# Two-layer block on eight cores: order of the first projections, and where the bias column is summed

**Trace summary.** How to read it: one execution, slowest core, us unless ns; L and a number is a source line. 1 busy time by engine, 2 the same in 40 slices (tenths; PEclk the granted TensorE clock), 3 DMA queues, 4 the chain that set the end, 5 groups by cost and what they waited for, 6 DMA issues and landing times.

```text
span 1738.3 us, 19711 instructions; the slowest of 8 cores (1731.5 to 1738.3 us)
## 1 busy us (share of the span) xinstructions
PE 1644.7 (95%) x7648; PEld 748.6 (43%) x7648; DVE 506.7 (29%) x684; ACT 285.7 (16%) x458; POOL 98.4 (6%) x156
## 2 busy tenths in 40 slices
PE   5585999899999999999999999999999999999996
PEld 3133434444444444444444444444444444444442
DVE  3777687201311131022102212103111310231036
ACT  0467733400010000000000000000000000000035
POOL 2030130000000000000000000000000000000000
PEclk9687999999999999999999999999999999999998
DMA  9936685653253335425443697334443253337234
GB/s 151 195 94 149 140 148 123 147 94 73 49 98 73 73 63 104 76 49 96 74 79 61 102 170 121 73 73 73 88 82 73 49 97 73 73 82 136 73 121 170
DMA packets 24186, 171.32 MB, mean 99 GB/s; under 512 B 4448, under 2 KB 4576, under 8 KB 7328
## 3 DMA queue, kind: packets, MB, share of 16 engines
q0 software_dynamic: 17632, 135.01, 44.4%
q1 hardware_dynamic: 6464, 35.05, 5.7%
HBM read 288.28 MB, written 16.78 MB: 175 GB/s over the span
## 4 chain that ended last, share of the span: by engine, by line
PE 91%; DVE 3%; issue 3%; ACT 2%; DMA 1%; POOL 0%; DVEq 0%; ACTq 0%; SPq 0%; POOLq 0%
PE big L554 56%; PE big L575 28%; PE big L500 1%; PE big L412 1%; PE big L404 1%; DVE s_xs L1171 1%; PE big L423 1%; PE big L478 1%; DMA s_o<-ones 1%; PE big L489 1%; DVE s_dBu L1162 0%; PE big L518 0%; ACT s_z4T L859 0%; ACT s_junk L835 0%; PE big L585 0%
## 5 line engine op out<-in xcount | busy, mean ns | idle before, releaser
L554 PE MATMUL big<-s_z4T,s_gubuf 128*128 128x512 bf16 x4608 | 1007.0, 380 | 5.1 <-ACT s_z4T L859 5.1
L554 PEld LDWEIGHTS big<-s_z4T,s_gubuf 128*128 128x128 bf16 x4608 | 450.9, 98 | 554.7 <-issue 18.9
L575 PE MATMUL big<-s_wdbuf,s_h 128*128 128x512 bf16 x2304 | 502.0, 380 | 0.0
L575 PEld LDWEIGHTS big<-s_wdbuf,s_h 128*128 128x128 bf16 x2304 | 225.8, 98 | 274.8 <-issue 4.4
L1253 DVE TENSOR_TENSOR s_h<-big,s_gs 128x512 bf16<-128x512 f32 x136 | 94.0, 691 | 823.0 <-PE big L554 822.4
L1058 ACT ACTIVATE s_gs<-big 128x512 bf16<-128x512 f32 x133 | 79.4, 597 | 1243.2 <-PE big L554 1243.1
L1278 DVE TENSOR_TENSOR s_facc<-big,s_facc 128x1024 f32<-128x1024 f32 x96 | 117.6, 1225 | 218.2 <-PE big L575 218.2
L1508 POOL DMA_DIRECT2D s_gubuf<-Wgu x80 | 42.6, 533 | 927.1 <-PE big L554 918.2
L1171 DVE TENSOR_TENSOR_SCAN s_xs<-s_dA,s_state,s_dBu 128x512 f32<-128x512 f32 x36 | 47.6, 1322 | 8.1 <-DVE s_dBu L1162 7.2
L818 ACT ACTIVATE s_dA<-big,s_A 128x512 f32<-128x512 f32 x48 | 32.9, 685 | 45.3 <-PE big L478 30.0
L1511 POOL DMA_DIRECT2D s_wdbuf<-Wdn x20 | 10.8, 538 | 462.9 <-PE big L575 439.9
(11 more groups left out here) (179 smaller groups left out, 520.9 us busy)
## 6 DMA issues: line engine op xcount, KB each, us to landing
s_gubuf<-Wgu POOLq DMA_DIRECT2D x80, 1024.0 KB, 9.2
s_wdbuf<-Wdn POOLq DMA_DIRECT2D x20, 2048.0 KB, 15.9
s_xcb<-xTc POOLq DMA_DIRECT2D x16, 512.0 KB, 20.2
s_x2e<-x_stash SPq DMA_DIRECT2D x8, 1024.0 KB, 6.5
out<-s_x2e SPq DMA_DIRECT2D x7, 1024.0 KB, 4.1
x_stash<-s_mrA SPq DMA_DIRECT2D x6, 1024.0 KB, 12.8
s_xtA<-xtok SPq DMA_DIRECT2D x4, 1024.0 KB, 11.3
s_xtB<-xtok SPq DMA_DIRECT2D x4, 1024.0 KB, 7.8
```

What stands on the lines that cost most here:

```text
L554: m = e.matmul(slot[q_of(n)][:, 512 * up:512 * up + 512], gubuf[L % NGR][:, 2048 * up + 128 * kk:2048 * up + 128 * kk + 128], z4T[g][:, 51 ...
L575: m = e.matmul(slot[q_of(n)][:, 512 * b:512 * b + 512], h_sb[g][:, 512 * k + 128 * (tt % 4):512 * k + 128 * (tt % 4) + 128], wdbuf[G % 2][ ...
```

**Timings so far.**

| what | value |
|---|---|
| median of 3 runs | 1742.7 us (1741.48 to 1971.1) |
| the profiled execution: its time, its span on the slowest core | 1739.85 us, 1738.3 us |
| TensorE busy in the span | 1644.7 us (95%) |
| VectorE, ScalarE, GpSimd busy | 506.7, 285.7, 98.4 us |
| TensorE busy in the first ten slices of 43 us, tenths | 5585999899 |
| granted TensorE clock there, tenths | 9687999999 |
| chain that ended last: gate/up L554, down L575 | 56%, 28% |

**Task.**

```python
x = x + layernorm(attn(layernorm(x)))          # x: (4, 2048, 2048)
x = x + layernorm(ffn(layernorm(x)))

def attn(f):                                   # a selective state-space layer
    h = layer_norm(f, ln_w, ln_b) @ in_proj_W.T            # 2048 -> 96
    h = silu(conv1d(h, conv_w, taps=3, padding=1) + conv_b)
    dbc = h @ x_proj_W.T                                   # 96 -> 6 + 16 + 16
    delta = softplus(dbc[..., :6] @ dt_proj_W.T + dt_proj_b) * 0.001
    y = selective_scan(h, delta, A, B=dbc[..., 6:22], C=dbc[..., 22:], D)
    return y @ out_proj_W.T + f
# ffn: shared gate/up/down of width 8192 plus a routed one of 1024, times a router weight
```

**Modification.** The bias column is summed on VectorE (a product, a sum over the 16 feature blocks, and one matmul with a column of ones), between squares of the first chunk. In the first chunk the three pieces of a tile run as sum, squares, product; the pieces for the one halo column come before the last tile, with two of their sums taken on VectorE. The first chunk's bf16 copy of u and its relu move from ScalarE to VectorE. In the first scan, the second chunk's pieces sit one step or more earlier on ScalarE and VectorE, its `dus` stands at step 10 instead of behind the scan, and two of its tile pieces on TensorE go ahead of the scan.

```diff
@@ -406,6 +409,7 @@
             m.then_inc(p_ip, 1)
         def ip_s(c, q):
+            e.wait_ge(d_x[c % 2][q], 16 * (c // 2 + 1))
             if q == 0 and c:
                 e.wait_ge(a_t1, c)
             for k in range(4 * q, 4 * q + 4):
@@ -436,7 +440,10 @@
             return pb[3] if c < 2 else pb[7]
         def xproj(c):
-            e.wait_ge(a_ubf, c + 1)
+            if c == 0:
+                e.wait_ge(v_ubf, 1)
+            else:
+                e.wait_ge(a_ubf, c)
             if c == 1 or c == 3:
                 e.wait_ge(a_Bp, c)
             elif c == 2:
@@ -449,7 +456,10 @@
         def sel_b(c):
             e.wait_ge(a_ab, c + 1)
-            e.wait_ge(a_rl, c + 1)
+            if c == 0:
+                e.wait_ge(v_rl, 1)
+            else:
+                e.wait_ge(a_rl, c)
             e.matmul(cb(c)[:, :], selBbf[:], dbc_bf[:], start=True, stop=True).then_inc(p_sb, 1)
         def sel_c(c):
@@ -581,48 +591,46 @@
         e.wait_ge(v_wr, 1)
         e.matmul(pb[4][:, 0:96], ones128[:], Wsum[:], start=True, stop=True).then_inc(p_cs, 1)
         e.wait_ge(k_const, 16 * NCONST)
-        for k in range(KC):
-            m = e.matmul(pb[3][0:96, 0:1], inpT_f32[:, 96 * k:96 * (k + 1)], lnb_sb[:, k:k + 1],
-                         start=(k == 0), stop=(k == KC - 1))
-        m.then_inc(p_c0, 1)
-        for i in range(9):
-            ip_part(0, i)
-        e.wait_ge(v_xhsq, 1)
-        for k in range(KC):
-            e.matmul(pb[5][0:96, 0:1], ones96bf[:], xh_bf[:, k:k + 1], start=(k == 0), stop=(k == KC - 1))
-        for k in range(KC):
-            e.matmul(pb[5][0:96, 1:2], ones96bf[:], xhsq[:, k:k + 1], start=(k == 0), stop=(k == KC - 1))
+        for q in range(3):
+            ip_s(0, q)
+            ip_q(0, q)
+            ip_w(0, q)
+        e.wait_ge(v_xhsq, 3)
+        e.matmul(pb[5][0:96, 0:2], ones128[:, 0:96], xh2[:], start=True, stop=True)
         for k in range(KC):
             m = e.matmul(pb[5][0:96, 2:3], inpTbf[:, 96 * k:96 * (k + 1)], xh_bf[:, k:k + 1],
                          start=(k == 0), stop=(k == KC - 1))
         m.then_inc(p_h, 1)
-        for i in range(9, 12):
-            ip_part(0, i)
+        e.wait_ge(v_cs0, 1)
+        e.matmul(pb[3][0:96, 0:1], c0sum[:], ones128[:, 0:1], start=True, stop=True).then_inc(p_c0, 1)
+        ip_s(0, 3)
+        ip_q(0, 3)
+        ip_w(0, 3)
         for i in range(6):
             ip_part(1, i)
         e.wait_ge(v_c, 1)
-        e.wait_ge(k_castc, 96)
+        e.wait_ge(k_castc, 80)
         xproj(0)
+        ip_part(1, 6)
         dtproj(0)
+        ip_part(1, 7)
+        ip_part(1, 8)
         sel_b(0)
-        for i in range(6, 9):
-            ip_part(1, i)
+        ip_w(1, 3)
+        ip_s(1, 3)
         e.wait_ge(v_h, 2)
         for j in range(NJ):
             scan_in(0, j)
             if j == 0:
-                ip_w(1, 3)
-                ip_s(1, 3)
-            elif j == 1:
                 ip_q(1, 3)
+            elif j == 6:
+                r1(0)
             elif j == 8:
                 xproj(1)
             elif j == 9:
                 dtproj(1)
             elif j == 10:
                 sel_b(1)
-            elif j == 11:
-                r1(0)
         sel_c(1)
         for j in range(NJ):
             scan_in(1, j)
@@ -757,8 +765,7 @@
         def ubf(c):
             e.wait_ge(v_u, c + 1)
-            if c:
-                e.wait_ge(p_xpj, c)
+            e.wait_ge(p_xpj, c)
             if c == 2:
                 e.wait_ge(g_pr, 12)
             e.activation(u_bf[:], u_ch[c % 2][:], AF.Copy).then_inc(a_ubf, 1)
@@ -779,7 +786,8 @@
             if c:
                 e.wait_ge(v_dus, c)
             e.activation(sp1_b[:], cb(c)[0:96, :], AF.Abs, bias=dtb_sb[:]).then_inc(a_ab, 1)
-            e.activation(sp2_b[:], cb(c)[0:96, :], AF.Relu, bias=dtb_sb[:]).then_inc(a_rl, 1)
+            if c:
+                e.activation(sp2_b[:], cb(c)[0:96, :], AF.Relu, bias=dtb_sb[:]).then_inc(a_rl, 1)
         def soft2(c):
             e.wait_ge(a_ab, c + 1)
@@ -892,30 +900,29 @@
         stat2(0)
         sig_a(0)
         sig_b(0)
-        ubf(0)
         dbc(0)
         soft1(0)
         soft2(0)
         b_rows(0)
         for j in range(NJ):
             decay(0, j)
-            if j == 1:
+            if j == 0:
                 stat1(1)
-            elif j == 3:
+            elif j == 2:
                 stat2(1)
+            elif j == 4:
+                sig_a(1)
             elif j == 5:
-                sig_a(1)
+                sig_b(1)
             elif j == 6:
-                sig_b(1)
+                square(2, 0)
             elif j == 7:
-                square(2, 0)
+                ubf(1)
             elif j == 8:
-                ubf(1)
+                dbc(1)
             elif j == 9:
-                dbc(1)
+                soft1(1)
             elif j == 10:
-                soft1(1)
-            elif j == 11:
                 soft2(1)
         b_rows(1)
         c_rows(1)
@@ -1133,7 +1140,8 @@
             u = u_ch[c % 2]
             b = xp_b[c % 2]
             if c >= 2:
-                e.wait_ge(a_ubf, c - 1)
+                if c == 3:
+                    e.wait_ge(a_ubf, 1)
                 e.wait_ge(v_du, c - 1)
             e.tensor_scalar(u[:], b[:, 0:512], convw_sb[:, 0:1], None, ALU.mult).then_inc(v_cv, 1)
             e.wait_ge(v_cv, 3 * c + 1)
@@ -1143,12 +1151,22 @@
         def u_fin(c):
             e.wait_ge(a_sig, c + 1)
+            if c == 0:
+                e.scalar_tensor_tensor(u_bf[:], u_ch[0][:], tc(T_CB), e_b[:], ALU.add, ALU.mult).then_inc(v_ubf, 1)
             e.scalar_tensor_tensor(u_ch[c % 2][:], u_ch[c % 2][:], tc(T_CB), e_b[:],
                                    ALU.add, ALU.mult).then_inc(v_u, 1)
+        def relu0():
+            e.wait_ge(p_dt, 1)
+            e.wait_ge(a_ab, 1)
+            e.tensor_scalar(sp2_b[:], pb[3][0:96, :], dtb_sb[:], 0.0, ALU.add, ALU.max).then_inc(v_rl, 1)
+
         def dus(c):
             e.wait_ge(a_sp, 2 * c + 2)
-            e.wait_ge(a_rl, c + 1)
+            if c == 0:
+                e.wait_ge(v_rl, 1)
+            else:
+                e.wait_ge(a_rl, c)
             e.tensor_add(dus_bf[c % 2][:], sp2_b[:], sp1_b[:]).then_inc(v_dus, 1)
             e.wait_ge(v_dus, c + 1)
             e.scalar_tensor_tensor(du_bf[c % 2][:], dus_bf[c % 2][:], F_DU0 if c == 0 else F_DU, u_ch[c % 2][:],
@@ -1291,6 +1309,17 @@
         e.wait_ge(k_const, 16 * NCONST)
         e.wait_ge(a_A2e, 1)
         e.tensor_scalar_mul(A2[:], A2[:], -0.001).then_inc(v_A2, 1)
+        e.tensor_mul(inpT_f32.rearrange("p (k m) -> p k m", m=96), inpT_f32.rearrange("p (k m) -> p k m", m=96),
+                     lnb_sb[:].unsqueeze(2).to_broadcast([128, 16, 96])).then_inc(v_wl, 1)
+        e.wait_ge(k_xh, 16)
+        e.tensor_mul(xhsq[:], xh_bf[:], xh_bf[:]).then_inc(v_xhsq, 1)
+        e.reduce_sum(xh2[:, 0:1], xh_bf[:], axis=mybir.AxisListType.X).then_inc(v_xhsq, 1)
+        e.wait_ge(v_xhsq, 2)
+        e.reduce_sum(xh2[:, 1:2], xhsq[:], axis=mybir.AxisListType.X).then_inc(v_xhsq, 1)
+        square(0, 2)
+        e.wait_ge(v_wl, 1)
+        e.reduce_sum(c0sum[:], inpT_f32.rearrange("p (k m) -> p m k", m=96), axis=mybir.AxisListType.X).then_inc(v_cs0, 1)
+        square(0, 3)
         e.wait_ge(p_c0, 1)
         e.tensor_copy(tc(T_C0), pb[3][0:96, 0:1]).then_inc(v_c, 1)
         e.tensor_add(tc(T_SW), convw_sb[:, 0:1], convw_sb[:, 1:2]).then_inc(v_c, 1)
@@ -1303,10 +1332,6 @@
         e.tensor_scalar_add(tc(T_CBR), tc(T_CB), GUARD).then_inc(v_c, 1)
         e.tensor_mul(tc(T_E0), tc(T_C0), F_M0).then_inc(v_c, 1)
         e.tensor_mul(tc(T_EH), tc(T_C0), F_ML).then_inc(v_c, 1)
-        square(0, 2)
-        e.wait_ge(k_castc, 96)
-        e.tensor_mul(xhsq[:], xh_bf[:], xh_bf[:]).then_inc(v_xhsq, 1)
-        square(0, 3)
         e.wait_ge(p_h, 1)
         e.wait_ge(a_h, 1)
         e.scalar_tensor_tensor(tc(T_HV), pb[5][0:96, 1:2], INV_D, tc(T_HT),
@@ -1321,17 +1346,19 @@
         u_fin(0)
         square(1, 2)
         square(1, 3)
+        relu0()
         dus(0)
         for j in range(NJ):
             scan(0, j)
-            if j == 2:
+            if j == 1:
                 var(1)
-            elif j == 4:
+            elif j == 3:
                 xp(1)
                 conv(1)
-            elif j == 7:
+            elif j == 6:
                 u_fin(1)
-        dus(1)
+            elif j == 10:
+                dus(1)
         for j in range(NJ):
             scan(1, j)
         var(2)
@@ -1535,9 +1562,10 @@
             e.tensor_mul(pr_of(m)[:], xs_b[j % 2][:], C_b[:]).then_inc(g_pr, 1)
         e.dma_start(out=xq(0, 0), in_=xTc_h[0, :, 0:2048]).then_inc(d_x[0][0], 16)
+        e.dma_start(out=xh_bf, in_=xh_h).then_inc(k_xh, 16)
         e.wait_ge(k_in, 48)
         load_x(0, 1)
-        for dst, src in [(xh_bf, xh_h), (xprojTbf, xprojT_h), (dtprojTbf, dtprojT_h), (selBbf, selB_h),
```

(17 more changed lines are left out.)

**Effect.** Faster: a run takes 0.85% less time than it did.

| | before | after |
|---|---|---|
| median of the runs | 1742.61 us | 1727.61 us |
| ratio after to before, 95% interval | | 0.9915 [0.9893, 0.9938] |
| profiled execution: time, span of the slowest core | 1739.85 us, 1738.3 us | 1727.83 us, 1726.3 us |
| TensorE busy | 1644.7 us (95%) | 1637.0 us (95%) |
| VectorE, ScalarE busy | 506.7, 285.7 us | 512.8, 285.0 us |

The kernel is 15.0 us faster (1742.61 - 1727.61), 0.85%.

A forecast was written before the change was run, and what follows sets the result against it. A chain hopping between engines, mostly on VectorE, was taken to set the first 130 us, with TensorE full from about 330 us; 6.2 + 1.8 + 1.5 = 9.5 us of 1742.7 gave 1733 us, range 1727 to 1740.

The forecast's parts named there:

- three terms, 6.2, 1.8 and 1.5: Gains in us at the first variance, from there to the first scan step, and in the first scan; 9.5 together.
- That the early lead reaches the end whole: TensorE busy without a gap from about 330 us, so the early chain's gain reaches the end whole, nothing more.
- The front: variance 6.2 us earlier: First chunk's variance starts near 31.5 us instead of 37.76, with the float32 bias column moved from TensorE to VectorE.
- The x projection about 7 us earlier: First chunk's chain: x projection, at 48.99 us before, starts about 7 us earlier; bf16 copy of u leaves ScalarE.
- One us more from the pieces in the gaps: Before the first scan input: five TensorE pieces instead of three, two in gaps where it had waited; 1 us more.
- where I had said 8: First scan step, at 58.76 us before, comes 8 us earlier in all.
- 1.5 us of waits leaving the first scan: First scan, 36.35 us before: about 1.5 us of waits go with the second chunk's pieces one step earlier.

The follow-up runs named there:

- the front of the change alone: Changed kernel with everything behind the first variance put back as it was before; 1734.25 us against 1741.02 for the kernel before, ratio 0.9963.
- the rest alone: Changed kernel with bias column, order of pieces and halo sums put back as before the change; 1733.63 us against 1741.02, ratio 0.9962.

**Why the prediction was right in the whole and wrong in parts.**

The kernel got 15.0 us faster (1742.61 to 1727.61 us, ratio 0.9915 [0.9893, 0.9938]) because one chain of dependent steps at its start, which no engine fills, became shorter in three places, and nothing behind it takes anything back. In the traces, as medians over the eight cores, the lead is 5.9 us at the first variance, 8.5 us at the first scan step, 11.5 us at the second chunk's first product, and 11.3 us at the end. The prediction was 1733 us, a gain of 9.5 us in three terms, 6.2, 1.8 and 1.5, with a range of 1727 to 1740 us; the measured time lies at its fast end.

*That the early lead reaches the end whole* held. TensorE is busy for 40.00 of 40.00 us at 400 us in both kernels, and the feed-forward part only moved forward. The parts add: the front of the change alone measured a ratio of 0.9963, the rest alone 0.9962, and their product, 0.9925, lies in the interval of the whole; in single traces they gain 7.3 and 6.5 us at the end, more than the whole's 11.3, so the sum is no closer than that.

*The front: variance 6.2 us earlier* was right in size (5.9 in the median, 6.2 between the slowest cores), but by luck: the reasons that I gave do not add up to it. The float32 block of 4.96 us off TensorE, less about half of the 4.5 us that its sum costs VectorE, is some 2.7 us. Two things for which I had named no gain made up the rest. One is the order: sums of x need no weights, so in the changed kernel the first piece starts at 16.4 us, while VectorE is still centring them (written at 18.5); with the product first again it waited 2.09 us and the variance came 2.5 us later. The other is the pieces for the halo column, which hold TensorE for 1.0 us instead of 2.1 ahead of the last tile; no run put these back alone. With the float32 block alone put back the variance came 3.2 us later. These shares cannot simply be added. With the block back the first piece starts at 21.3 us, when the weights have long been written (18.4), so the order gains an earlier start only once the block is gone. That kernel's variance still came 2.6 us earlier than before the change: there the halo pieces are 1.3 us shorter, and the last tile's product, 0.9 us, runs behind the squares instead of ahead of them. Nor is the column free on VectorE: in the changed kernel the variance starts 0.9 to 1.3 us after the last sum of squares instead of 0.2, since its chain runs over the column's sum, the last square, the small operations and ScalarE.

*The x projection about 7 us earlier* failed: 5.3 us in the median, 4.7 between the slowest cores. I let the bf16 copy of u on VectorE set its start. In the changed kernel's trace (slowest core) the copy's operation, started at 40.49 us, takes 0.75 us, while the x projection starts at 44.26, right behind six tile pieces that TensorE runs first; in the kernel before it stood right behind the same six. What moved it is where the clock fell. TensorE waited 3.12 us for the scaled product and 1.60 us for a square there, and on every core the granted clock dropped to 0.50 for a while. On five of eight cores of the changed kernel that lay under the pieces behind the square (0.50 from 36 to 40 us on the slowest core), and from the variance to the x projection they took 12.4 to 12.6 us. On the other three it came earlier and was over before the square came (0.51 from 33 to 36 us on core 1), and they took 10.8; in the kernel before seven cores took 11.2 to 11.3. With the front of the change alone, and the copy still on ScalarE, five cores took the same 10.8 us. So the move of the copy, which no run made alone, shows no gain here.

*One us more from the pieces in the gaps* was the term with the wrong mechanism. I counted pieces and idle time. What the gaps cost was clock. In the kernel before TensorE waited 0.83 and 1.50 us between the three projections; on five of eight cores the granted clock was then 0.50 and the next three pieces took 1.91 us or more instead of 1.03. From the x projection to the first scan step that stretch was 9.7 to 9.8 us on those cores and 6.81 on the others; with the pieces in the gaps it is 6.37 on all. With the pieces alone put back behind the projections, five cores took 10.1 to 10.2 us again, a core that kept the upper level 7.1, and the kernel lost 3.6 us of its gain (two executions). This made good what the x projection missed, and so the first scan step came 8.5 us earlier, where I had said 8: two errors that happened to cancel. The Trainium skill, page "TensorE: Matmul & The Clock Gate", section "HAM oscillation — how this bites in real kernels", says that work behind waits can start at the lower clock, and that keeping TensorE fed avoids paying for it again and again; the trace agrees on five cores of the kernel before, with 0.50 behind the waits, and not on the other three, with 1.00 behind the same waits. The waits in the page's example, of 3 to 5 us for a DMA, are longer than these.

*1.5 us of waits leaving the first scan* was the mis-sized term: from 36.34 us to 33.34, that is 3.0 us. With the old places alone put back the scan took 35.98 us, so the places carry 2.64 of the 3.0, and four waits returned, 0.50, 0.71, 0.62 and 1.01 us. I had taken only the last from the rows, and half a microsecond for the others. The remaining 0.37 us stood before the last of the 12 scan operations of the kernel before, on all eight cores and with no releaser in the trace; with the front of the change alone it is gone, too (35.98 us on every core), and its cause is open.

Between the 11.3 us of the traces (12.0 on the slowest core) and the 15.0 us of the timed medians 3 us stay open. The kernel before was quicker in its profiled execution (1739.85 us) than in the median of its timed ones; the changed kernel was not (1727.83 against 1727.61 us). How many cores run at the lower clock does not explain it. In the 13 timed executions of the kernel before that the experiments' ratios count, one to five cores have a mean granted clock of 0.968 to 0.971, the others 0.973 or more, and the slowest core is one of the former each time; but with one such core the time was 1742.29 us, and with five it was 1739.78, 1741.45 and 1742.36. In the changed kernel's three such executions every core has 0.973 or more. Where the 3 us come from stays open.

**What to carry to other kernels.**

Where one chain crosses the engines at a kernel's start and the rest is one full engine, read the gain station by station on every core, since gains overlap and the slowest core sets the time. Put ready matmuls into the gaps between short dependent ones: here that saved not only the gap but the clock of what follows. And start an accumulation with the operands that are there first; here that gained an earlier start only once nothing else held the engine until the others were there.

**What was unexpected of the hardware.**

Waits of only 0.83 and 1.50 us between short matmuls were followed by the lower clock level on five of eight cores and by the upper level on three, in one execution and with the same waits; the pieces behind took 1.91 us or 1.03 us. The same kernel has thus two lengths of this stretch, 9.8 and 6.8 us, core by core. And a fall of the clock can cost nothing: ahead of the changed kernel's x projection it fell on all eight cores, and three of them, where it was over before a square that TensorE had to wait for anyway, took 10.8 us instead of 12.4 to 12.6.
